# A four-layer graph-attention kernel: centring of the last two layers moved from GpSimd to VectorE, with a new order of turns

## The edit

`center` runs on VectorE for layers 2 and 3, in turns behind those that write x; `center0` keeps layer 0's centring on GpSimd. The operations, their shapes and their buffers are the same. The semaphores are renamed and counted anew (mean and centred block now count on one semaphore), and the strings of TURNS are other strings for all engines; most of their characters are as before.

```diff
-    "sx": (4,), "sq": (3, 4), "ve": (4,), "mn": (3, 4), "rs": (4, 3), "hn": (3, 4), "hT": (4, 2), ...
+    "sx": (4,), "sq": (3, 4), "ve": (4,), "rs": (4, 3), "hn": (2, 4, 2), "hn0": (4, 2), "hT": (4, 2), ...
...
 TURNS = {
     "pe": (
...
+        def center(e, w, b, l, ns=range(NBLK)):
+            for n in ns:
+                if b < B:
+                    s = b % LANES
+                    m, x = sm[s], xs[b % XSLOTS]
+                    w.wait_ge(*at("xh" if l == 2 else "x2", b, n, 1))
+                    e.tensor_scalar(m["mn"][:, n:n + 1], m["sx"][:, n:n + 1], 1.0 / F, None, ALU.mult).then_inc(up("hn", b))
+                    w.wait_ge(*at("hn", b, l - 2, n, 0))
+                    e.tensor_scalar(hns[s][:, n, :], x[:, n, :], m["mn"][:, n:n + 1], 0.0, ALU.subtract, ALU.max).then_inc(up("hn", b))
+                yield
...
@@ tensor_batch, turn @@
-                        w.wait_ge(*(at("hn1", b, n) if l == 1 else at("hn", b, SQ[l], n)))
+                        w.wait_ge(*(at("hn1", b, n) if l == 1 else at("hn", b, l - 2, n, 1) if l else at("hn0", b, n, 1)))
...
@@ vector_batch @@
             yield from third(2)
             yield from second(3)
+            yield from center(e, w, b, 2, (0, 1, 2))
             yield from third(3)
+            yield from center(e, w, b, 2, (3,))
...
                 if i:
                     yield from finish2(i - 1)
+                if i > 1:
+                    yield from center(e, w, b, 3, (i - 2,))
+            yield from center(e, w, b, 3, (2,))
             yield from finish2(3)
+            yield from center(e, w, b, 3, (3,))
...
@@ pool_batch @@
             yield from power(e, w, b, 1)
             yield from presum(2, 0)
-            yield from center(e, w, b, 2)
             yield from power(e, w, b, 2)
-            yield from center(e, w, b, 3)
             yield from power(e, w, b, 3)
-            yield from center(e, w, b + LANES, 0)
+            yield from center0(e, w, b + LANES, 0)
             yield from power(e, w, b + LANES, 0)
             yield from presum(4, 1)
```

More of the change, by code:

```diff
@@ L74 @@
[L74 to L98, removed]
@@ L99 @@
-        "vvuvvvvuuvvuvvvvuuuvuuuvvuvvuvvvvv"
+        "w00ww0000ww0ww0000w00w11w0www0ww1111www1www00ww00w010122110000101000100122002000000000000200010120000111000100"
+        "01022101000000001211110011000022101111101110000000111001122111200001101010010000100331111122133122111111112233"
+        "22321123111312212321212111112122222223321122222332211121221212213112212212212121244222223323333244433433242334"
+        "42222342323322222233333323334422333334433222323323323433333322232223233323355344334444554554433543344553344353"
@@ new lines @@
+        "44333533343444444444444453344455443333434435444444333334343346444445564555546656655446544555664454645544444455"
+        "45555555565545566455655444454555465544555544454545457555756656656677766767556755755665766566555557556666766666"
+        "66666755766655655656665576666665556556556666677666778877887887786678687766678676776666666777777777776678877886"
+        "67667776867777666677777766767796777877897888879989988779877888997787978877777788788888888988788997889887777878"
+        "8879887788887778787878a888a899899899aaa99a9a889a88a88998a9989988888a889999a9999999999a88a999889889899988a99999"
@@ new lines @@
+        "988898898899999aa999aabbaabbabbaab99ab9baa999ab9a9aa9999999aaaaaaaaaaa99abbaabb99a99aaa9b9aaaa9999aaaaaa99a9aa"
+        "c9aaabaabcabbbbaccbccbbaacbaabbbccaabacabbaaaaaabbabbbbbbbbcbbabbccabbcbbaaaababbbacbbaabbbbaaababababdbbbdbcc"
+        "bccbccdddccdcdbbcdbbdbbccbdccbccbbbbbdbbccccdccccccccccdbbdcccbbcbbcbcccbbdccccccbbbcbbcbbcccccddcccddeeddeede"
+        "eddeccdeceddcccdecdcddcccccccdddddddddddccdeeddeeccdccdddcecddddccccddddddccdcddfcdddeddefdeeeedffeffeeddfedde"
+        "eeffddedfdeeddddddeedeeeeeeeefeedeeffdeefeeddddedeeedfeeddeeeedddedededegeeegeffeffeffgggffgfgeefgeegeeffegffe"
@@ new lines @@
+        "ffeeeeegeeffffgffffffffffgeegfffeefeefefffeegffffffeeefeefeefffffggfffgghhgghhghhgghffghfhggfffghfgfggfffffffg"
+        "ggggggggggffghhgghhffgffgggfhfggggffffggggggffgfggifggghgghighhhhgiihiihhggihgghhhiigghgighhgggggghhghhhhhhhhi"
+        "hhghhiighhihhgggghghhhgihhgghhhhggghghghghjhhhjhiihiihiijjjiijijhhijhhjhhiihjiihiihhhhhjhhiiiijiiiiiiiiiijhhji"
+        "iihhihhihiiihhjiiiiiihhhihhihhiiiiijjiiijjkkjjkkjkkjjkiijkikjjiiijkijijjiiiiiiijjjjjjjjjjjiijkkjjkkiijiijjjiki"
+        "jjjjiiiijjjjjjiijijjlijjjkjjkljkkkkjllkllkkjjlkjjkkklljjkjljkkjjjjjjkkjkkkkkkkklkkjkklljkklkkjjjjkjkkkjlkkjjkk"
@@ new lines @@
+        "kkjjjkjkjkjkmkkkmkllkllkllmmmllmlmkklmkkmkkllkmllkllkkkkkmkkllllmllllllllllmkkmlllkklkklklllkkmllllllkkklkklkk"
+        "lllllmmlllmmnnmmnnmnnmmnllmnlnmmlllmnlmlmmlllllllmmmmmmmmmmmllmnnmmnnllmllmmmlnlmmmmllllmmmmmmllmlmmolmmmnmmno"
+        "mnnnnmoonoonnmmonmmnnnoommnmomnnmmmmmmnnmnnnnnnnnonnmnnoomnnonnmmmmnmnnnmonnmmnnnnmmmnmnmnmnpnnnpnoonoonoopppo"
+        "opopnnopnnpnnoonpoonoonnnnnpnnoooopoooooooooopnnpooonnonnonooonnpoooooonnnonnonnoooooppoooppqqppqqpqqppqoopqoq"
+        "ppooopqopoppooooooopppppppppppoopqqppqqoopoopppoqoppppooooppppppoopoppropppqppqrpqqqqprrqrrqqpprqppqqqrrppqprp"
@@ new lines @@
+        "qqppppppqqpqqqqqqqqrqqpqqrrpqqrqqppppqqpqqprqqppqqpqqpppqpqqprrsqqqqrrrrsqqqrrsssrsrsqqrrsqqsqqrrqsqrqqrqqqqqr"
+        "rrrrrrrrrrrrrsssqqsrrqqqrqrrrqrrqqsrrrrrrqqqrqqrqqrstsrrrrrrrtssttssttssrrtssttrrrrssrssrtsrrsrrrrssssssrsssss"
+        "sssttrrsssttssrrrrsssrtssrssrssrrrsrrsrrsuttusssssssttuuuttusttusttsuusssttstuststtssssstttttttsttttstttuuutts"
+        "uttssssttttuttsttsssttsstsstsstttttuuvvttuuutuvvvuuvuuvttuuvvttttuutvututvttvtttuutuuuuuuuuuuuttvuvtuutttvtuuu"
+        "uttuutttuuuuuuttuvvtuuvvvuuuvuuvvvvuvvvvuvvtvvvvvvvvvvvvvvuuvvvuvuvvvvuuvvvvvvuvuvuvvvvuvvvvuuuuvvuvvvvvuuvvvv"
@@ L100 @@
+        "vvvvuuuuvvuvvuvvuuuvuuuvuvvuvvvvvv"
     ),
     "dve": (
[L102 to L110, removed]
@@ L141 @@
[L141 to L145 removed]
+        "wwwww00wwww00w0000ww000000000w000000w1000000w100w00000w01w1www00w11110www0111110011101021010011011210101111010"
@@ new lines @@
+        "00000000101010100101001000000000000002000001012002222111100122200001120200000000000001100100001021002122111111"
+        "11102021200101011210120020000000010011211111112112122020011211110201120000221021200200000331122111121211111111"
+        "11112123112111121231122333333321313323331211123221222122221111111211212313223332222222222222221112232222122133"
+        "33311212133313332332111222211112442233222222333222322232223242323343224444444424342443222323332333333222322342"
+        "22323323324244443334333332333332233434332332344422432344243434244223333422223233354433333333345444333333343454"
@@ new lines @@
+        "33544455555555354345553354334444344344433333434333444335445444444444454454554434443344545535355343433555453455"
+        "33554444333343446454544446555445444544444454654465556666656646645666445445564555555544445444545455445556554655"
+        "55555655656654454555556454666664455446665645666555564444445575566555557465565565655555656576755766777777657757"
+        "77766555566665666556665555556555657767667676666766666666665556676666565677777565677557767657775566665555656776"
+        "66666666667678877666766678678668778878888886878688667667777677767776666676667667778677877787787778787666778788"
@@ new lines @@
+        "78867677776778666887788878886676667776796787767787777988877877787777778798779888999998997997899977877889788888"
+        "8877778777878788778889887988888889889899877878888897879999977887799989789998888977777788a889988888a79889889898"
+        "88889898a9a88a99aaaaaa98aa8aaaa9988889999899988999888888988898aa9a99a9a9999a999999999988899a99998989aaaaa8989a"
+        "a88aa9a98aaa8899998888989aa99999999999a9abbaa999a999ab9ab99baabbabbbbbb9bab9bb99a99aaaa9aaa9aaa99999a999a99aaa"
+        "b9aabaaabaabaaababa999aababbabb9a9aaaa9aab999bbaabbbabbb99a999aaa9ac9abaa9aabaaaacbbbaabaaabaaaaaabacbaacbbbcc"
@@ new lines @@
+        "cccbccaccabcccaabaabbcabbbbbbbaaaabaaabababbaabbbcbbacbbbbbbbcbbcbccbaababbbbbcabacccccaabbaacccbcabcccbbbbcaa"
+        "aaaabbdbbccbbbbbdacbbcbbcbcbbbbbcbcbdcdbbdccddddddcbddbddddccbbbbccccbcccbbcccbbbbbbcbbbcbddcdccdcdccccdcccccc"
+        "ccccbbbccdccccbcbcdddddbcbcddbbddcdcbdddbbccccbbbbcbcddcccccccccccdcdeeddcccdcccdecdecceddeedeeeeeecedeceeccdc"
+        "cddddcdddcdddcccccdcccdccdddecddedddeddedddededcccddedeedeecdcddddcddeccceeddeeedeeeccdcccdddcdfcdeddcddeddddf"
+        "eeeddedddeddddddedfeddfeeefffffeffdffdefffddeddeefdeeeeeeeddddedddededeeddeeefeedfeeeeeeefeefeffeddedeeeeefded"
@@ new lines @@
+        "fffffddeeddfffefdefffeeeefddddddeegeeffeeeeegdfeefeefefeeeeefefegfgeegffggggggfeggeggggffeeeeffffefffeefffeeee"
+        "eefeeefeggfgffgfgffffgffffffffffeeeffgffffefefgggggefefggeeggfgfegggeeffffeeeefefggfffffffffffgfghhggfffgfffgh"
+        "fghffhgghhghhhhhhfhghfhhffgffggggfgggfgggfffffgfffgffggghfgghggghgghggghghgfffgghghhghhfgfggggfgghfffhhgghhhgh"
```

(119 more changed lines are left out.)

77 lines of the change are left out of this document (removed), and 2 rows, old and new, of the table SHARED.

## The computation

```python
def _layernorm(x, axis=-1, eps=1e-5):
    m = jnp.mean(x, axis=axis, keepdims=True)
    v = jnp.var(x, axis=axis, keepdims=True)
    return (x - m) / jnp.sqrt(v + eps)

def _L3_gnn_ref(inp, adj, W, a):          # the other layers are of this kind
    h = jnp.matmul(inp, W)
    e_src = jnp.einsum('bnf,f->bn', h, a1)
    e_dst = jnp.einsum('bnf,f->bn', h, a2)
    e = jax.nn.leaky_relu(e_src[:, :, None] + e_dst[:, None, :], negative_slope=ALPHA)
    e = jnp.where(adj[None, :, :] == 0, NEG_INF, e)
    attention = jax.nn.softmax(e, axis=-1)
    h_prime = jnp.matmul(attention, h)
    return jax.nn.relu(h_prime)

# each layer: x = x + gnn(relu(layernorm(x)), adj, ...)
h = jnp.maximum(_layernorm(x, axis=-1), 0.0)
x = x + _L3_gnn_ref(h, adj, L3_gnn_W, L3_gnn_a)
```

## Where the time went without the edit

| | kernel before |
|---|---|
| time, median of 3 | 2885.9 us |
| profiled execution | 2888.46 us |
| span of its trace | 2886.6 us |
| TensorE matmul (PE) busy | 2830.6 us, 98% |
| VectorE (DVE) busy | 2479.5 us, 86% |
| ScalarE (ACT) busy | 2166.1 us, 75% |
| GpSimd (POOL) busy | 971.2 us, 34% |
| granted TensorE clock | 0.995 |

### One profiled run, no edit

One profiled execution on the slowest core, in us unless ns is written; L12 is line 12 of the kernel. 1 busy time (PEld: TensorE's weight loads), 2 busy tenths in 40 slices (PEclk: granted clock), 3 DMA queues, 4 the chain that ended last, 5 costly groups with the idle time before them and its releaser, 6 DMA issues. The chain is left out here.

```text
span 2886.6 us, 66890 instructions
## 1 busy us (share of the span) xinstructions
PE 2830.6 (98%) x25368; PEld 2597.1 (90%) x25368; DVE 2479.5 (86%) x6793; ACT 2166.1 (75%) x5791; POOL 971.2 (34%) x1243
## 2 busy tenths in 40 slices
PE   7999999999999999999999999999999999999998
PEld 6989989999999999998999999998989999999986
...
GB/s 81 9 1 16 16 16 16 1 16 16 16 16 16 2 16 16 16 16 9 9 16 16 16 16 10 7 16 16 16 16 3 15 16 16 16 16 2 9 8 15
DMA packets 16800, 42.05 MB, mean 15 GB/s; under 512 B 5344, under 2 KB 7392, under 8 KB 16480
## 3 DMA queue, kind: packets, MB, share of 16 engines
...
## 5 line engine op out<-in xcount | busy, mean ns | idle before, releaser
L663 PE MATMUL bank<-hw,R 128*128 128x257 f32 x3072 | 713.0, 382 | 0.9 <-ACT hw L1185 0.4
L663 PEld LDWEIGHTS bank<-hw,R 128*128 128x128 f32 x3072 | 565.8, 190 | 76.6 <-issue 4.8
L1368 POOL TENSOR_SCALAR mn<-sx 128x1 f32<-128x1 f32 x384 | 114.3, 298 | 1208.7 <-DVE x L1066 652.7
L878 DVE SCALAR_TENSOR_TENSOR R<-bank,E,mask_ne 128x512 f32<-128x512 f32 x640 | 453.1, 742 | 20.3 <-PE bank L697 10.7
L1371 POOL TENSOR_SCALAR Z<-x,mn 128x256 f32<-128x256 f32 x268 | 344.5, 1285 | 26.3
L593 PE MATMUL bank<-wfc_hi,oThi 128*128 128x256 f32 (+1 forms) x1024 | 304.5, 297 | 0.0
L593 PE MATMUL bank<-wfc_hi,oTlo 128*128 128x256 f32 (+1 forms) x1024 | 289.9, 283 | 0.0
L593 PE MATMUL bank<-wfc_lo,oThi 128*128 128x256 f32 (+1 forms) x1024 | 289.7, 283 | 0.0
L697 PEld LDWEIGHTS bank<-hw,R 128*64 128x64 f32 x8192 | 250.9, 138 | 21.7 <-issue 16.2
L697 PE MATMUL bank<-hw,R 128*64 128x65 f32 x8192 | 268.6, 224 | 0.0
L1382 POOL TENSOR_TENSOR Z<-Z 128x512 f32<-128x512 f32 x64 | 85.3, 1333 | 480.0 <-ACT Z L1162 280.8
...
## 6 DMA issues: line engine op xcount, KB each, us to landing
...
```

The source lines that it names most:

```text
L663: ins = e.matmul(bk[:, 0:257], P[:, j, i * 128:(i + 1) * 128], hw[:, j, 0:257], start=(j == 0), stop=(j == NBLK - 1))
L878: e.scalar_tensor_tensor(P[:, t, :], bank_of(b, "row", p)[:, :], m["E"][:, 1, h, j:j + 1], mask[:, j, :], ALU.max, ALU.mult).then_inc(up(" ...
L1368: e.tensor_scalar(m["mn" + z][:, n:n + 1], m["sx" + z][:, n:n + 1], 1.0 / F, None, ALU.mult).then_inc(up("mn", b))
```

## A guess before measuring

The prediction took TensorE to bound the kernel: 2885.9 us, less 12 for waits on GpSimd's centring, plus 5 for new waits on VectorE, about 2879 us, between 2862 and 2898 us.

## Measured

The edit hardly moved the run time (-0.16%).

The changed kernel takes 2881.5 us (median of 20 runs) against 2886.2 us for the kernel before (median of 20 runs beside it). The ratio is 0.9984, with a 95% interval of 0.9977 to 0.9991: a gain of 0.16%, 4.7 us. That lies inside the range 2862 to 2898 us, but the gain is smaller than the 0.2% from which on the prediction speaks of faster. One of the 20 runs of each kernel was far longer (15919 and 8228 us) and hardly moves the medians. One profiled execution (2880.97 us) has a span of 2879.2 us.

The account below looks back on a forecast made before the run.

Parts of the forecast that it names:

- TensorE bounds the kernel and only its idle time is to be had: Middle two stretches of 1300 us: TensorE idle only 19.5 us; the change can give only part of the idle centring causes.
- a hand-off by VectorE is worth about 12 us: Last two layers' centring: about half of the transposes' 24.8 us of waits for GpSimd goes away, roughly 12 us.
- The duration it started from, 1162 ns on GpSimd: Last two layers: centring a block takes 1162 ns on GpSimd, so on VectorE the last block is ready some 0.7 us sooner.
- the longer queue of VectorE costs some 5 us: VectorE's queue, shared by three batches: its other products come later, bringing new TensorE waits of some 5 us.
- 292 + 150 ns a block, 113 us in all: VectorE's price for the moved centring: 256-element and one-column operations, 32 batches x 2 layers x 4 blocks, 113 us more.
- the new order keeps the new waits small: New order of turns: keeps small the some 5 us of new TensorE waits expected from VectorE's longer queue.
- The likeliest class: Whole kernel: faster by over 0.2%, chance 0.53; within 0.2% had 0.22, slower 0.25.
- The strongest way to the other side: VectorE at 92% without slack: TensorE's middle idle grows to some 35 us, only 5 us of waits go; about 2896 us.

## Looking back

### Why the prediction was right in its number and wrong in two of its terms

**The main cause of the outcome.** The change gains 4.7 us of 2886 (ratio 0.9984) because taking GpSimd's wide operations away from beside VectorE is worth 12.9 us, while the rest of the change costs 8.6 us. The new order costs 3.1 us, and the move itself, a longer queue on VectorE and a shorter way to TensorE, costs 5.5 us net. In runs that took one step after the other:

| step | time, us | difference |
|---|---|---|
| kernel before | 2885.8 | |
| new order for the engines, centring still on GpSimd | 2888.9 | +3.1 |
| and VectorE also does the centrings, unread | 2908.8 | +19.9 |
| and TensorE reads VectorE's | 2894.4 | -14.4 |
| and GpSimd's 256-column work is taken off: the changed kernel | 2881.5 | -12.9 |

The steps sum to -4.3 us and not to -4.7, since the changed kernel was timed beside 2886.2 us and the others beside 2885.8 or 2885.9. The longer queue of VectorE eats more than the whole gain of the hand-off (the way from VectorE's x to TensorE's transposes), and what turns the balance is that GpSimd's 256-column operations no longer run beside VectorE. With the old order of turns the same move took 2913.1 us, 27.3 us more than before. A step's size belongs to this sequence of steps; another sequence was not run. Between executions with the same mean granted clock (0.996 or 0.995) the gain is about 3.6 us, so the clock alone does not make it.

**That TensorE bounds the kernel and only its idle time is to be had: right in the main.** It was idle for 19.5 us of the middle 2600 us and is for 18.2 us now, at a granted clock of 1.00, the 2.4 GHz level, in both. The gain could only be small. But between the two profiled executions, 7.4 us apart, only 4.0 us are idle time; 3.4 us are busy time of TensorE, which was taken as fixed. (The idle time of the last 71 us was put at 13.3 us; the trace ends 0.4 us before that stretch does, and it was 12.9.)

**That a hand-off by VectorE is worth about 12 us, half of the waits for GpSimd's centring: near in number, not in its reason.** The transposes waited 24.8 us for centring and now wait 5.3 us. But with the new order and every centring still on GpSimd they waited only 8.2 us, so the order alone took most of that wait away, in exchange for waits on VectorE's products (7.8 to 26.9 us). The wait came back to 22.2 us when VectorE's queue was made longer with unread work, and reading VectorE's centring then won 14.4 us: mostly what the queue had cost just before. The duration it started from, 1162 ns on GpSimd, was the median; the mean of the same operations was 1285.

**That the longer queue of VectorE costs some 5 us: this is the term that was mis-sized; it measured 19.9 us** in the new order with TensorE still reading GpSimd. Queue and hand-off together were forecast to gain 7 us and cost 5.5. The forecast had 292 + 150 ns a block, 113 us in all; the operations took 354 + 147 ns, 128.2 us. That is a small error. The large one is that no row stood behind the 5 us. VectorE runs one fixed queue for three batches, and what stands behind a centring can be later by up to half a microsecond. The way it went was also another: not more waiting for VectorE's other products (26.9 and 27.3 us without and with the added work), but more waiting for GpSimd's centring (8.2 and 22.2 us), probably since VectorE writes x later.

**What was missing in the sum: GpSimd's load on VectorE, worth 12.9 us.** The prediction weighed only what GpSimd's centring delivered, not what it did to its neighbour. With a load like the old one put back on GpSimd as unread work the kernel took 2894.4 us, and VectorE's write of x in layer 2 went from 425 back to 467 ns. With that load made of one-column operations instead, and GpSimd busy for 1049.5 us rather than 575.6, it took 2880.7 us and the write 425 ns. So it is the wide operations and not GpSimd's time or its later results. The trace of the kernel before already held the sign: the write of x in layer 2 took 471 ns on average, and the like operation in layer 1 took 425:

```profile
L1040 DVE SCALAR_TENSOR_TENSOR x<-Z,x 128x256 f32<-128x256 f32 x128 | 54.4, 425 | 4.4
```

This agrees in the main with the Trainium skill, "SBUF — State Buffer", section "Who interferes with whom", which says that VectorE shares one pair of SBUF ports with GpSimd, and that two SBUF inputs, or a two-port mode, are what makes a VectorE instruction contend. In the run with GpSimd loaded, two operations with two SBUF tensors got clearly longer (425 to 467 and 479 to 571 ns), and the weighting of a PSUM bank did not (741 to 742 ns). The write of x in layer 1 stayed at 425 ns, though it has two SBUF tensors: in 124 of its 128 cases GpSimd stood waiting for it. That of layer 3 stayed too (428 ns), and why was not looked into. The centring, with one tensor and a column of means, went from 354 to 389 ns; which mode it ran in no row shows.

The same section says that against a two-port mode the loser blocks for the whole of the other's instruction. The durations recorded here do not show so much: the longest centring in that run is 599 ns against 352 for the shortest, beside GpSimd operations of at least 1151 ns, and the idle time recorded ahead of all centrings is 9.1 us with and without the load.

**That the new order keeps the new waits small: half right.** It was worth 31.6 us to the moved kernel, without which the change would be a clear loss; but it is no gain in itself (2888.9 us at the old place), and it is the order that brought the new waits for VectorE's other products: joined exponentials, score maxima, attention weights, low parts.

**The errors cancel.** The queue cost 15 us more than forecast, the hand-off was worth 2 us more, the relief of GpSimd 13 us and the order's own 3 us of cost were not in the sum: 2879 + 15 - 2 - 13 + 3 = 2882, which is the measured time. The number was near by that luck and not because the sum was complete. The likeliest class was missed by a little: a chance of 0.53 was given to a gain of over 0.2%, and it came to 0.16%.

**The strongest way to the other side, no slack on VectorE in a fixed order, did happen, in the old order:** with the same move and the old order of turns, TensorE's idle time in the middle stretches was 30.7 us and not 19.5, and the time was 2913.1 us, even beyond the 2896 us that was named for it. TensorE waited there 26.7 us for VectorE's other products, against 7.8 us in the kernel before, and 13.0 us for centring, against 24.8.
